# Causal attention: all projections ahead of the four periods, wider maxima and exponential units

## Chip, cores and metric

One Trainium2 chip (trn2), 8 cores, no communication between them. Two cores share each of four batch elements: both compute the first layer for all 512 tokens, and each the second for its own 256. The metric is device time of the slowest core, in microseconds (us). The engines are PE (TensorE, products), ACT (ScalarE), DVE (VectorE), POOL (GpSimd) and SP (SyncE, which here issues all DMAs).

## The reference, cut to what matters

Two blocks, each an adaptive layernorm, an attention and a second layernorm with a mixture of experts. The change lies in the first attention:

```python
# b = 4, t = 512, EMB = 128, HEADS = 16, d = 8; scale = d ** -0.25
q = (x @ Wq).reshape(b, t, h, d) * scale
k = (x @ Wk).reshape(b, t, h, d) * scale
v = (x @ Wv).reshape(b, t, h, d)
dot = jnp.einsum('bqhd,bkhd->bhqk', q, k)
dot = jnp.where(causal[None, None], dot, -jnp.inf)
attn = jax.nn.softmax(dot, axis=-1)
out = jnp.einsum('bhqk,bkhd->bqhd', attn, v).reshape(b, t, h * d)
return out @ Wo
```

After it come x + ga * attention, a layernorm, a mixture of 8 experts of which 2 are taken and a shared one (the MoE stage), then the second block with a relative attention of its own and a mixture of 64 experts.

## The kernel before, in words

The 16 heads go in four groups (NG = 4) of four (HG = 4). Heads of a group lie in four strips of 32 partitions; in a strip three parts hold rounded and residual values, so that products in fp32r reach fp32's precision, and one row holds the negated maximum. `NB` = 4 is the number of tiles of 128 tokens. A softmax is computed in two passes. In the first, `scores` makes queries x keys for a tile of 128 queries (row i of the triangle, up to 512 keys), adds the causal mask by a product with an identity, and DVE takes each row's maximum (`maximum`). The maxima are turned to the other layout by PE (`turn_maxima`) and added to the queries' stack by DVE (`add_maxima`, giving qmax). In the second pass `key_scores` makes keys x queries, already less the maximum, ACT takes the exponential (`exp`), and `values` multiplies by the values with a column of ones, which gives the sums; `copy_out` (ACT), `sums` (PE, a turn) and `normalise` (DVE) finish the group.

Ahead of both passes of a group: `project_queries` and `project_keys` (one fp32 product over 512 columns each, written to a bank of PSUM), `round_queries` and `round_keys` (ACT), `stack_queries` and `stack_keys` (DVE, which reads the rounded tile and the bank), and `pad_keys` (POOL): four copies of 32 partitions, one a head, into zeroed tiles `keys`. These lie in memory that the last mixture's weights take over later.

A unit of maxima is two heads and one row i, eight a group, with a bank of PSUM for each head; units use bank pairs 0, 1 and 2, 3 in turn, and a unit waits for the maximum of the unit two before it. A unit of exponentials is one head and one kind: kind 0 is key tile 0 (512 columns), kind 1 tiles 1 and 3 (384 + 128), kind 2 tile 2 (256): twelve a group, in banks 4 and 5 in turn, and each waits for the exponential of two units before.

Everything of this runs by an order written out by hand, the same on each engine: `before()`, then `body(p)` for five periods. In `before` groups 0 and 1 are projected and group 0's maxima taken, with three `keep_clock` products (idle ones, which only keep PE at work) after each unit. In period p PE turns the maxima of group p, starts the maxima scores of group p + 1 (which wait on `k_padded` for all of that group's keys), does the values of group p - 1, and then alternates key scores of p with scores of p + 1; between them stand the projections of group p + 2 (`more`, periods 0 and 1), both in bank 7, one behind the stack of the other. Engines take their instructions in order, so whatever stands behind a waiting one waits as well.

POOL takes, between the pads of one group and the next, `2 * PIECES` = 10 steps, that is 5 pieces, of `prepare_weights`: a piece is 512 columns of weights that come from memory through the two buffers of `raw`, cast to fp32r (L1902) and their residual (L1911). SP's `load_raw` issues the load of a buffer when the pieces of the load before the last are split. The last period (p = 4) has only the values, the sums and the turn of x (`turn_x`) in it; a table of ACT is loaded at its start.

Of the kernel before, what the change touches and what calls it, by code (L numbers as in the profile page):

```python
# [22 lines left out]
P = 128  # L23
# [12 lines left out]
HG = 4  # L36
# [369 lines left out]
def add_causal_attention(nc, ps, xT, xP, hT, vall, wqk, wv, output, gate, k, keys, selection, raw_split, start, background):  # L406
# [9 lines left out]
    with ExitStack() as ctx:  # L416
# [5 lines left out]
        key_bank = lambda g: ps[:, (6, 5, 7, 7)[g], :]  # L422
# [5 lines left out]
        NST = 3 * HG  # L428
# [20 lines left out]
        NS = 2 * NB  # L449
        score_banks = lambda s: (0, 1) if s % 2 == 0 else (2, 3)  # L450
        exp_bank = lambda u: ps[:, 4 + u % 2, :]

        def bank_of(u):

            pair, n = divmod(u, 6)
            return 2 * pair + n % 2, n // 2
# [6 lines left out]
        block = ctx.enter_context(nc.Block())  # L463

# [10 lines left out]
        def _(pe):  # L475
            def project_queries(g):
                if g >= 2:
                    pe.wait_ge(qmax_ready, g - 1)
                    pe.wait_ge(k_stacked, g)
                    pe.wait_ge(start["modulation"].ready, 1)  # L480
                pe.matmul(query_bank(g), wqk[:, 0, g, :], hT[:], start=True, stop=True).then_inc(query_done, 1)

            def project_keys(g):
                if g >= 2:
                    pe.wait_ge(q_stacked, g + 1)
                pe.matmul(key_bank(g), wqk[:, 1, g, :], hT[:], start=True, stop=True).then_inc(key_done, 1)

            def project_values():
                pe.wait_ge(k_stacked, 1)
# [4 lines left out]
            def scores(g, s):  # L494
                pair, i = divmod(s, NB)
# [6 lines left out]
                wait_past(pe, max_ready, g * NS + s - 1)  # L502
                w = max(i + 1, 2) * P
                tile = slice(i * P, (i + 1) * P)
                for n, bank in enumerate(score_banks(s)):
                    h = 2 * pair + n
                    if g == 0:
                        r = slice(h * QW, (h + 1) * QW)
                        pe.matmul(ps[:, bank, 0:w], qst[0][r, tile], kst[0][r, 0:w], start=True, stop=False, skip_group_check=True)
                    else:  # L510
                        pe.matmul(ps[:, bank, 0:w], qst[g % 2][:, tile], keys[g * HG + h][:, 0:w], start=True, stop=False, skip_group_check=True)
                for bank in score_banks(s):
                    mm = pe.matmul(ps[:, bank, tile], k["ident_bf"], k["causal_bf"], start=False, stop=True, skip_group_check=True)  # L513
                mm.then_inc(scores_ready, 1)

            def turn_maxima(g):
                pe.wait_ge(max_ready, NS * (g + 1))
                pe.wait_ge(k_stacked, min(g + 2, NG))
                if g == NG - 1:
                    pe.wait_ge(output.gated_ready, 1)  # L520
# [4 lines left out]
            def key_scores(g, u):  # L525
# [5 lines left out]
                wait_past(pe, exp_ready, g * NST + u - 1)  # L531
                h, kind = bank_of(u)
                bank = exp_bank(g * NST + u)
                for j, c in PARTS[kind]:
                    pe.matmul(bank[:, c:c + T - j * P], keys[g * HG + h][:, j * P:(j + 1) * P], qmax[:, j * P:T], start=(c == 0), stop=False, skip_group_check=True)
                for _, c in PARTS[kind]:
# [3 lines left out]
            def values(g, j):  # L540
# [3 lines left out]
                pe.wait_ge(exp_ready, NST * g + HALF + 2 * (kind_of[j] + 1))  # L544
# [22 lines left out]
            def idle_products(p, count):  # L567
                if p == NG:
                    keep_clock(pe, k, ps[:, 0, :], count)

            def before():
# [11 lines left out]
            def body(p):  # L583
                now, ahead, more, tail = p < NG, p + 1 < NG, p + 2 < NG, p > 0
# [10 lines left out]
                for u in range(NST):  # L595
# [4 lines left out]
                    if tail:  # L600
# [3 lines left out]
                        elif u == 4:  # L604
                            if p == NG:
                                turn_x()
                            sums(p - 1)
                            idle_products(p, 6)
# [12 lines left out]
        def _(act):  # L621
            def round_queries(g):
                act.wait_ge(query_done, g + 1)
                wait_past(act, q_stacked, g)
                act.copy(q_hi[:], query_bank(g)).then_inc(q_rounded, 1)

            def round_keys(g):
                act.wait_ge(key_done, g + 1)
                wait_past(act, k_stacked, g)
                act.activation(k_hi[:], key_bank(g), ACT.Identity, bias=k["one_row"], scale=1.0).then_inc(k_rounded, 1)  # L630

            def exp(g, u):
# [4 lines left out]
                w = WIDTHS[kind]  # L637
                act.activation(pT[:, (g * HG + h) % NPT, kind * T:kind * T + w], exp_bank(n)[:, 0:w], ACT.Exp, scale=SCALE).then_inc(exp_ready, 1)  # L638
# [17 lines left out]
            def body(p):  # L656
                now, more, tail = p < NG, p + 2 < NG, p > 0
                if p == NG:
                    load_table(act, k, ACT.Sqrt)
                for u in range(NST):  # L660
                    if now:
                        exp(p, u)
                    if u == 2 and tail:
                        copy_out(p - 1)
                    if u == 3 and more:
                        round_queries(p + 2)
                    if u == 6 and more:
                        round_keys(p + 2)
                    if u == 1 and p == 0:
                        copy_values()  # L670

# [3 lines left out]
        def _(ve):  # L675
            def stack_queries(g):
                ve.wait_ge(q_rounded, g + 1)
                wait_past(ve, scores_ready, NS * (g - 1))
# [1451 lines left out]
```

## Time and profile before

| | before |
|---|---|
| runs shown | 269.48 and 287.21 us, median 278.34 |
| profiled execution | 269.62 us |
| its span (slowest core) | 267.8 us; all cores 266.9 to 267.8 |
| PE busy | 251.0 us, 94% |
| DVE busy | 176.7 us, 66% |
| ACT busy | 145.1 us, 54% |
| POOL busy | 131.3 us, 49% |
| granted clock of TensorE | 1.000 on every core |

The page gives each engine's busy time over one execution. The causal attention, with its preparation, runs from about 10.7 to 81 us of the span, the MoE stage from about 88 to 133.

### The profile page before, as it was taken

To read this page: it belongs to the slowest core of one execution; us is meant where nothing else is said; L and a number is where in the kernel's file an instruction comes from. 1 tells how busy PE (TensorE), PEld (TensorE's weight loads), DVE (VectorE), ACT (ScalarE), POOL (GpSimd) and SP (SyncE) were. 2 spreads that over 40 slices of the span, in tenths; PEclk is the share of its full clock that TensorE was granted. 3 is DMA by queue.
4 is the path that set the end of the run, shared out by engine and by line. 5 is a ranking of instruction groups with operands and counts; after the bars stand their busy time and mean duration, and the time that the engine had idled before them with its cause. 6 is when DMAs were issued, how large, how long until landed. Compare 5 with 4: busy or idle time off the path is not lost. (4 is left out here: it accounts for less than half of the span.)

```text
span 267.8 us, 4902 instructions; the slowest of 8 cores (266.9 to 267.8 us)
## 1 busy us (share of the span) xinstructions
PE 251.0 (94%) x1700; PEld 189.7 (71%) x1700; DVE 176.7 (66%) x424; ACT 145.1 (54%) x271; POOL 131.3 (49%) x193
## 2 busy tenths in 40 slices
PE   8988889798999999999879999999999999799995
PEld 5646556556556678878656776789989885599994
DVE  1577763757126799999795686779858562582563
ACT  4540545535574565356615757756656566578900
POOL 9538968688911199940080387459857400100000
PEclk9999999999999999999999999999999999999999
DMA  5793312320200504000015400000000000000000
GB/s 137 166 253 104 84 76 78 121 81 6 85 0 0 149 10 153 24 2 1 0 39 166 170 0 0 4 0 2 0 5 0 2 0 2 0 2 0 1 0 22
DMA packets 6456, 13.03 MB, mean 49 GB/s; under 512 B 1696, under 2 KB 4000, under 8 KB 6304
## 3 DMA queue, kind: packets, MB, share of 16 engines
q1 hardware_dynamic: 6432, 12.72, 16.2%
q8 instruction: 14, 0.23, 0.4%
q14 instruction: 10, 0.08, 0.1%
HBM read 12.59 MB, written 0.13 MB: 47 GB/s over the span
## 5 line engine op out<-in xcount | busy, mean ns | idle before, releaser
L638 ACT ACTIVATE cau_pT<-ps 128x512 f32<-128x512 f32 (+1 forms) x48 | 24.4, 530 | 28.5 <-PE ps L537 28.1
L1214 DVE CUSTOM_DVE_ANT_0 ps<-ps,rel_diag 128x512 f32<-128x512 f32 x32 | 22.3, 700 | 15.4 <-PE ps L937 14.0
L698 DVE TENSOR_REDUCE cau_negmax<-ps 128x2 f32<-128x256 f32 (+3 forms) x32 | 25.6, 822 | 8.9 <-PE ps L513 8.7
L1118 ACT ACTIVATE rel_probs<-ps,rel_negmax 128x512 f32<-128x512 f32 x32 | 22.0, 691 | 11.7 <-DVE rel_negmax L1214 11.1
L67 PE MATMUL ps<-idle 128*128 128x256 bf16 x163 | 24.7, 291 | 2.7 <-DVE ln_modulated L368 1.2
L1123 ACT COPY rel_pT<-ps 128x512 f32<-128x512 f32 x31 | 18.1, 584 | 11.8 <-PE ps L1018 11.8
L1509 PE MATMUL ps<-h_hi,up_hi 128*128 128x512 f32 (+1 forms) x68 | 24.0, 353 | 0.0
L1911 POOL TENSOR_TENSOR up_lo<-raw,up_hi 128x512 fp32r<-128x512 f32 (+1 forms) x18 | 22.9, 1270 | 1.4
L1510 PE MATMUL ps<-h_lo,up_hi 128*128 128x512 f32 (+1 forms) x68 | 23.1, 340 | 0.0
L1511 PE MATMUL ps<-h_hi,up_lo 128*128 128x512 f32 (+1 forms) x68 | 23.1, 340 | 0.0
L67 PEld LDWEIGHTS ps<-idle 128*128 128x128 bf16 x163 | 16.6, 107 | 7.2 <-DVE ln_modulated L368 1.8
L1018 PE MATMUL ps<-const,rel_probs 128*128 128x128 f32 x128 | 19.2, 274 | 0.1
L1585 ACT CAST m_hid_hi<-m_hidden 128x512 fp32r<-128x512 f32 x17 | 10.6, 623 | 15.1 <-DVE m_hidden L1629 13.8
L983 PE MATMUL ps<-pe,rel_g 128*128 128x132 f32 x128 | 17.2, 276 | 0.0
L1687 PE MATMUL ps<-m_hidden,down 128*128 128x256 f32 x64 | 16.7, 383 | 0.0
L1018 PEld LDWEIGHTS ps<-const,rel_probs 128*128 128x128 f32 x128 | 14.6, 140 | 2.2 <-issue 0.5
L1755 DVE TENSOR_TENSOR m_hidden<-ps,m_acts 128x512 f32<-128x512 f32 x16 | 11.0, 691 | 7.6 <-PE ps L1706 6.3
L1609 DVE TENSOR_TENSOR m_hid_lo<-m_hidden,m_hid_hi 128x512 fp32r<-128x512 f32 x17 | 14.9, 877 | 1.3
L983 PEld LDWEIGHTS ps<-pe,rel_g 128*128 128x128 f32 x128 | 15.6, 190 | 0.1
L1509 PEld LDWEIGHTS ps<-h_hi,up_hi 128*128 128x128 f32 x68 | 12.8, 188 | 2.2 <-ACT m_acts L1597 0.3
L1369 POOL MEMSET r_stack<- 128x512 f32 (+1 forms) x2 | 0.8, 418 | 27.1 <-POOLq L194 27.1
L1511 PEld LDWEIGHTS ps<-h_hi,up_lo 128*128 128x128 f32 x68 | 12.8, 188 | 1.6
(311 smaller groups left out, 668.4 us busy)
## 6 DMA issues: line engine op xcount, KB each, us to landing
raw<-in_up SPq DMA_DIRECT2D x8, 512.0 KB, 4.5
down<-in_down SPq DMA_DIRECT2D x1, 2176.0 KB, 9.9
raw<-in_down SPq DMA_DIRECT2D x2, 512.0 KB, 4.4
const_own<-in_own SPq DMA_DIRECT2D x1, 522.0 KB, 5.3
wqk<-in_wqk SPq DMA_DIRECT2D x1, 512.0 KB, 5.9
raw<-in_pe SPq DMA_DIRECT2D x1, 512.0 KB, 3.9
raw<-in_wp SPq DMA_DIRECT2D x1, 512.0 KB, 4.8
wqk<-in_wqk SPq DMA_DIRECT2D x1, 384.0 KB, 4.6
```

The costliest lines, as they stand in the source:

```text
L67: pe.matmul(bank[:, 0:TQ], k["idle"][:, 0:P], k["idle"], start=True, stop=True, skip_group_check=True)
L638: act.activation(pT[:, (g * HG + h) % NPT, kind * T:kind * T + w], exp_bank(n)[:, 0:w], ACT.Exp, scale=SCALE).then_inc(exp_ready, 1)
L698: ve.tensor_reduce(negmax[:, i, col:col + QW + 1:QW], ps[:, first:first + 2, 0:(i + 1) * P], AX_X, ALU.max, negate=True).then_inc(max_read ...
L983: mm = pe.matmul(DIAG[:, i, m * REG:(m + 1) * REG], g32[n % 3][:, lo:lo + P], pe_32[:, m, keys], start=True, stop=True, skip_group_check=True)
L1018: tr = pe.transpose(bank[:, jj * TQ + i * P:jj * TQ + (i + 1) * P], probs[:, n % 2, i, j * P:(j + 1) * P], k["ident"])
L1118: act.activation(probs[:, n % 2, i, :], S(i), ACT.Exp, bias=negmax[:, n, i:i + 1], scale=-1.0).then_inc(exp_ready, 1)
L1123: act.copy(pT[:, n % NPT, 2 * half:2 * half + 2, :].rearrange("p j q -> p (j q)"), TURN).then_inc(copied, 1)
L1214: ve.tensor_tensor_reduce(S(i), S(i), diag_of(n, i), -1.0, -NEG, ALU.add, ALU.min, negmax[:, n, i:i + 1]).then_inc(max_ready, 1)
L1509: pe.matmul(out, w_hi, h_hi, start=True, stop=False, skip_group_check=True)
L1510: pe.matmul(out, w_hi, h_lo, start=False, stop=False, skip_group_check=True)
L1511: return pe.matmul(out, w_lo, h_hi, start=False, stop=True, skip_group_check=True)
L1911: pool.tensor_tensor(parts[n][1][:, to], src, rounded.bitcast(F32), ALU.subtract).then_inc(raw_split, 1)
```

## The change

1. The projections of groups 2 and 3 move from periods 0 and 1 to the preparation, in place of the idle products of four units. ACT copies their results from PSUM into memory that is free then: `kept`, two tiles in the second attention's wqk and two in `const_own`. ACT's rounding and DVE's stacks of these groups read the copies. The loads of these two tensors move from the head of the causal attention to the MoE stage, behind its first two loads of `raw`.
2. In groups 1 to 3 a unit of maxima for rows 0 and 1 holds all four heads, in one bank for row 0 and in two for row 1. Six units a group instead of eight.
3. Kind 2 of two heads becomes one unit with one exponential over 512 columns. Ten units a group instead of twelve.
4. Keys are stacked ahead of queries in groups 2 and 3, after the second and fourth units of maxima, and rounded after the second and fourth exponentials.
5. The period of the last group (`last_scores`) has an order of its own and four banks for exponentials (0, 3, 4, 5). The values of the group before, the gates' rows and the sums lie among the key scores, and the first values of the last group already stand ahead of the last key unit. The gates, `scale_weights` and the selection of x move there on DVE. In `end` the sums come ahead of the turn of x, with four idle products in place of six, and ACT's table is loaded behind them.

The core of the diff:

```diff
+        query_source = lambda g: query_bank(g) if g < 2 else start["kept"][2 * g - 4]
+        key_source = lambda g: key_bank(g) if g < 2 else start["kept"][2 * g - 3]
-        NST = 3 * HG
+        NST = 5 * HG // 2
-        NS = 2 * NB
+        FIRST_UNITS = tuple((i, pair) for pair in (0, 2) for i in range(NB))
+        units_of = lambda g: FIRST_UNITS if g == 0 else ((0, 0), (1, 0), (2, 0), (2, 2), (3, 0), (3, 2))
+        heads_of = lambda g, i: HG if g > 0 and i < 2 else 2
-        exp_bank = lambda u: ps[:, 4 + u % 2, :]
+        LAST = (NG - 1) * NST
+        exp_bank = lambda n: ps[:, 4 + n % 2, :] if n < LAST else ps[:, (0, 3, 4, 5)[(n - LAST) % 4], :]
 ...
             def project_queries(g):
-                if g >= 2:
-                    pe.wait_ge(qmax_ready, g - 1)
-                    pe.wait_ge(k_stacked, g)
-                    pe.wait_ge(start["modulation"].ready, 1)
+                if g == 2:
+                    pe.wait_ge(q_stacked, 1)
+                elif g == 3:
+                    pe.wait_ge(kept, 1)
 ...
-                for s in range(NS):
+                for s in range(len(FIRST_UNITS)):
                     scores(0, s)
-                    keep_clock(pe, k, ps[:, 7, :], 3)
+                    if s in (1, 4):
+                        project_queries(2 + s // 4)
+                    elif s in (2, 5):
+                        project_keys(2 + s // 4)
+                    elif s != 3:
+                        if s > 3:
+                            pe.wait_ge(kept, 3)
+                        keep_clock(pe, k, ps[:, 7, :], 3)
+
+            def last_scores(g):
+                turn_maxima(g)
+                values(g - 1, 0)
+                for u in range(NST):
+                    key_scores(g, u)
+                    if u == 1:
+                        values(g - 1, 1)
+                    elif u == 2:
+                        values(g - 1, 3)
+                    elif u == 3:
+                        values(g - 1, 2)
+                    elif u == 4:
+                        spread_gates()
+                    elif u == 5:
+                        sums(g - 1)
+                    elif u == 8:
+                        values(g, 0)
+
+            def end(g):
+                values(g, 1)
+                values(g, 3)
+                values(g, 2)
+                keep_clock(pe, k, ps[:, 0, :], 4)
+                sums(g)
+                turn_x()
 ...
-                    if ahead and u in (2, 4, 5, 6, 7, 8):
-                        scores(p + 1, (2, 4, 5, 6, 7, 8).index(u) + 2)
-                    if more and u == 3:
-                        project_queries(p + 2)
-                    if more and u == 6:
-                        project_keys(p + 2)
-                    if p == NG - 2 and u == 3:
-                        spread_gates()
+                    if ahead and u in (2, 4, 6, 7):
+                        scores(p + 1, (2, 4, 6, 7).index(u) + 2)
 ...
+                for g in (2, 3):
+                    act.wait_ge(query_done, g + 1)
+                    act.copy(query_source(g), query_bank(g)).then_inc(kept, 1)
+                    act.wait_ge(key_done, g + 1)
+                    act.copy(key_source(g), key_bank(g)).then_inc(kept, 1)
 ...
-                    if u == 2 and tail:
+                    if u == (4 if p == NG - 1 else 2) and tail:
                         copy_out(p - 1)
+                    if u == 1 and more:
+                        round_keys(p + 2)
                     if u == 3 and more:
                         round_queries(p + 2)
-                    if u == 6 and more:
-                        round_keys(p + 2)
 ...
-                if p == NG - 2:
+                if p == NG - 1:
                     ve.wait_ge(*start["flags"])
                     spread_gates()
-                if p == NG:
                     selection.select(ve)
-                for s in range(NS):
+                    scale_weights()
+                for s in range(len(units_of(1))):
                     if ahead:
                         maximum(p + 1, s)
-                    if p == NG - 2 and s == 5:
-                        scale_weights()
                     if p == 0 and s == 1:
                         start["modulation"].finish_rest(ve)
-                    if more and s == 2:
+                    if more and s == 1:
+                        stack_keys(p + 2)
+                    if more and s == 3:
                         stack_queries(p + 2)
-                    if more and s == 5:
-                        stack_keys(p + 2)
 ...
         def load_all(which):
             def run(sp):
-                for j in which:
+                for j in which[:2]:
                     load_raw(sp, j)
+                sp.dma_start(wqk[1][:], a["wqk1"].rearrange("p (m g n) -> p m g n", m=2, g=NG)).then_inc(attn_loaded[1], 16)
+                sp.dma_start(const_own[:], a["own"]).then_inc(attn_loaded[1], 16)
+                for j in which[2:]:
+                    load_raw(sp, j)
+                sp.wait_ge(attn_loaded[1], 48)
             return run
```

## Rows read from the trace of the kernel before

**Rows 1.** The page: its first line.

```profile
span 267.8 us, 4902 instructions; the slowest of 8 cores (266.9 to 267.8 us)
```

**Rows 2.** Stretches: length, busy of PE, PEld, DVE, ACT, POOL; clock, DMA share, GB/s.

```profile
14.30:23.40 9.10, 7.42 (x57) 4.07 (x57) 7.64 (x10) 2.18 (x3) 4.92 (x9) 1.00 0.82 242
...
53.12:66.75 13.63, 12.75 (x107) 8.36 (x107) 9.29 (x15) 6.43 (x13) 12.14 (x18) 1.00 0.13 41
66.75:80.60 13.85, 13.18 (x120) 7.76 (x120) 2.70 (x7) 8.86 (x17) 7.00 (x9) 1.00 0.13 43
```

**Rows 3.** DVE's timeline: start, duration, what it is [idle before <-releaser].

```profile
80.67 0.26 DVE L710 RECIPROCAL cau_recip<-ps 128x16 f32<-128x16 f32 x1 [5.54 <-PE ps L555]
...
96.11 1.18 DVE L1609 TENSOR_TENSOR m_hid_lo<-m_hidden,m_hid_hi 128x512 fp32r<-128x512 f32 x1
...
115.03 0.69 DVE L1609 TENSOR_TENSOR m_hid_lo<-m_hidden,m_hid_hi 128x512 fp32r<-128x512 f32 x1
```

**Rows 4.** POOL's timeline: pads (L766), pieces (L1902, L1911), rows (L145).

```profile
20.65 2.62 POOL L766 CAST up_hi<-cau_kst 32x512 fp32r<-32x512 f32 x4 [3.67 <-DVE cau_kst L687]
...
35.40 2.62 POOL L766 CAST up_lo<-cau_kst 32x512 fp32r<-32x512 f32 x4 [1.85 <-DVE cau_kst L687]
38.08 0.61 POOL L1902 CAST up_hi<-raw 128x512 fp32r<-128x512 f32 x1
...
48.20 0.61 POOL L1902 CAST pe_hi<-raw 128x512 fp32r<-128x512 f32 x1 [1.92 <-DMA raw<-in_pe]
...
51.20 2.62 POOL L766 CAST up_lo<-cau_kst 32x512 fp32r<-32x512 f32 x4 [1.03 <-DVE cau_kst L687]
...
96.81 0.96 POOL L1902 CAST up_hi<-raw 128x512 fp32r<-128x512 f32 x1
...
114.80 1.98 POOL L145 TENSOR_SCALAR rows_diag<-const,mod 128x128 f32<-128x128 f32 x3
```

**Rows 5.** PE's timeline: turns L522, scores L511, keys L535, values L547, gates L560.

```profile
23.40 0.66 PE L522 MATMUL ps<-const,cau_negmax 128*128 128x128 f32 x4 [0.99 <-DVE cau_negmax L698]
...
28.55 1.08 PE L481 MATMUL ps<-h,wqk 128*128 128x512 f32 x2
...
53.91 0.47 PE L511 MATMUL ps<-up_lo,cau_qst 128*128 128x256 f32 x2
...
56.50 0.51 PE L535 MATMUL ps<-cau_qmax,up_lo 128*128 128x512 f32 x1
...
56.89 0.48 PE L535 MATMUL ps<-cau_qmax,up_lo 128*128 128x512 f32 x1
...
58.59 0.60 PE L511 MATMUL ps<-up_lo,cau_qst 128*128 128x384 f32 x2
...
59.12 0.48 PE L535 MATMUL ps<-cau_qmax,up_lo 128*128 128x384 f32 x2
...
59.57 0.65 PE L560 MATMUL ps<-cau_wog,ones 128*128 128x256 f32 x2
...
60.61 0.71 PE L511 MATMUL ps<-up_lo,cau_qst 128*128 128x512 f32 x2
...
61.27 0.36 PE L535 MATMUL ps<-cau_qmax,up_lo 128*128 128x256 f32 x1
...
61.51 0.48 PE L511 MATMUL ps<-up_lo,cau_qst 128*128 128x256 f32 x2
...
66.75 0.61 PE L522 MATMUL ps<-const,cau_negmax 128*128 128x128 f32 x4
...
76.75 2.36 PE L547 MATMUL ps<-cau_pT,vall 128*32 128x512 f32 x32
...
127.69 0.81 PE L150 MATMUL ps<-rows_diag,ones 128*128 128x384 f32 x2
```

**Rows 6.** Groups of instructions, 10 to 82 us: DVE's longest maxima, and key stacks.

```profile
L698 DVE TENSOR_REDUCE cau_negmax<-ps 128x2 f32<-128x1024 f32 x8 | 9.8, 1222 | 0.1
...
L687 DVE SCALAR_TENSOR_TENSOR cau_kst<-cau_khi,const,ps 128x512 fp32r<-128x512 f32 x4 | 3.0, 746 | 2.0 <-ACT cau_khi L630 1.9
```

More of the change, by code:

```diff
@@ L463, in add_causal_attention, with keys_of @@
         block = ctx.enter_context(nc.Block())
+        def keys_of(g, h, count, lo, hi):
+            slab = keys[g // 2].rearrange("p (s t) -> p s t", t=T)
+            at = (g % 2) * HG + h
+            return slab[:, at:at + count, lo:hi] if count > 1 else slab[:, at, lo:hi]
         def periods(before, body):
@@ L501, in scores @@
                         pe.wait_ge(k_padded, HG * (g + 1))
[L502 to L506, printed above, removed]
+                wait_past(pe, max_ready, units_before(g) + s - 1)
+                tile, banks = slice(i * P, (i + 1) * P), score_banks(s)[:1 if g > 0 and i == 0 else 2]
+                w = max(i + 1, 2) * P if g == 0 else (i + 1) * P
@@ L507, in scores @@
+                per_bank = heads_of(g, i) // len(banks)
+                for n, bank in enumerate(banks):
+                    h, out = first + n * per_bank, ps[:, bank, 0:per_bank * w]
                     if g == 0:
                         r = slice(h * QW, (h + 1) * QW)
-                        pe.matmul(ps[:, bank, 0:w], qst[0][r, tile], kst[0][r, 0:w], start=True, stop=False, skip_group_check=True)
+                        pe.matmul(out, qst[0][r, tile], kst[0][r, 0:w], start=True, stop=False, skip_group_check=True)
@@ L510, in scores @@
                     else:
-                        pe.matmul(ps[:, bank, 0:w], qst[g % 2][:, tile], keys[g * HG + h][:, 0:w], start=True, stop=False, skip_group_check=True)
-                for bank in score_banks(s):
-                    mm = pe.matmul(ps[:, bank, tile], k["ident_bf"], k["causal_bf"], start=False, stop=True, skip_group_check=True)
+                        pe.matmul(out, qst[g % 2][:, tile], keys_of(g, h, per_bank, 0, w), start=True, stop=False, skip_group_check=True)
+                for bank in banks:
+                    diagonal = ps[:, bank, 0:per_bank * w].rearrange("p (h c) -> p h c", c=w)[:, :, tile]
+                    mm = pe.matmul(diagonal, k["ident_bf"], k["causal_bf"].unsqueeze(1).broadcast_to([P, per_bank, P]), start=False, stop=True, skip_group_check=True)
@@ L514, in scores @@
                 mm.then_inc(scores_ready, 1)
             def turn_maxima(g):
[L517 to L520, printed above, removed]
+                pe.wait_ge(max_ready, units_before(g + 1))
+                if g == 0:
+                    pe.wait_ge(kept, 3)
+                elif g == 1:
+                    pe.wait_ge(start["modulation"].ready, 1)
                 for i in range(NB):
@@ L530, in key_scores @@
                     pe.wait_ge(k_stacked, 2)
-                wait_past(pe, exp_ready, g * NST + u - 1)
+                if g < NG - 1:
+                    wait_past(pe, exp_ready, g * NST + u - 1)
+                elif u >= 2:
+                    pe.wait_ge(exp_ready, LAST + max(u - 3, 0))
                 h, kind = bank_of(u)
                 bank = exp_bank(g * NST + u)
-                for j, c in PARTS[kind]:
-                    pe.matmul(bank[:, c:c + T - j * P], keys[g * HG + h][:, j * P:(j + 1) * P], qmax[:, j * P:T], start=(c == 0), stop=False, skip_group_check=True)
-                for _, c in PARTS[kind]:
+                pieces = [(h, j, c) for j, c in PARTS[kind]] if kind < 2 else [(h + m, 2, m * 2 * P) for m in range(2)]
+                for head, j, c in pieces:
+                    pe.matmul(bank[:, c:c + T - j * P], keys_of(g, head, 1, j * P, (j + 1) * P), qmax[:, j * P:T], start=(c == 0), stop=False, skip_group_check=True)
+                for _, _, c in pieces:
                     mm = pe.matmul(bank[:, c:c + P], k["ident_bf"], k["future_bf"], start=False, stop=True, skip_group_check=True)
@@ L695, in maximum @@
                     ve.wait_ge(zeroed, 1)
-                first = score_banks(s)[0]
-                col = 2 * pair * QW + MAXROW
-                ve.tensor_reduce(negmax[:, i, col:col + QW + 1:QW], ps[:, first:first + 2, 0:(i + 1) * P], AX_X, ALU.max,
+                bank, heads, w = score_banks(s)[0], heads_of(g, i), (i + 1) * P
+                src = ps[:, bank:bank + (1 if g > 0 and i == 0 else 2), 0:w if heads == 2 else (HG * P)]
+                if heads == HG:
+                    src = src.rearrange("p b (h c) -> p (b h) c", c=w)
+                col = h * QW + MAXROW
+                ve.tensor_reduce(negmax[:, i, col:col + (heads - 1) * QW + 1:QW], src, AX_X, ALU.max,
                                  negate=True).then_inc(max_ready, 1)
```

82 lines of the change are left out of this document (44 added, 38 removed).

## The prediction, on record before the changed kernel ran

> **What bounds the kernel now.** I read the page first: a span of 267.8 us [rows 1]. Then the stretches of the head: the granted clock of TensorE (PE) is 1.00 in each, the 2.4 GHz level [rows 2]. The page's chain of waits reaches back only through the last expert stage, so for the head of the kernel the stretches and the timelines count. The causal attention has a preparation and four periods, one for each group of four heads. From the turn of one group's maxima to the next, the first two last 29.72 us together (23.40 to 53.12), the third 13.63 [rows 2]; the fourth, from 66.75 to the last division at 80.67, 13.92 [rows 2, 3]. PE is busy 12.75 of the third's 13.63, so fewer products there should shorten it, if nothing else ends later.
>
> GpSimd is what else can. In a period it splits five pieces of weights and then pads four heads' keys, and the next group's maxima scores wait for the pads. Its timeline [rows 4]: the pads of group 1 end at 23.27; ready for those of group 2 at 33.55 (35.40 less 1.85 of idle); the next piece at 38.08; a wait of 1.92 for a load; last piece done at 50.17 (51.20 less 1.03); pads of group 3 from 51.20 to 53.82. The scores of group 3 start at 53.91 [rows 5]: they already stand behind GpSimd. Its slack is 1.85 and 1.03 us, in which it waited for late keys, and no more.
>
> **The change, part by part.** *Projections of groups 2 and 3* leave periods one and two. Each is 1.08 us of busy [rows 5], some 0.85 of it issue. In the preparation each stands in place of three idle products, which were some 0.4: 4 x 0.45 = 1.8 more, less 0.4 for one unit that loses its idle products and gets no projection. In those 9.1 us PE is idle 1.7 and DVE, which takes the maxima, is busy 7.64 [rows 2]. Bounds: 0, if all fits the idle, and 1.4. I take the middle, +0.7, so the first turn comes at 24.1 in place of 23.40 [rows 5]. Of this the key stack of group 1, on which its pads wait, sees 0.4 (bounds 0 and 1.0), as it stands in the middle of the units. ACT's four copies of 0.6 fill its empty time (2.18 busy of 9.1 [rows 2]); without that cover each would cost its 0.6.
>
> *The DMAs.* wqk1 and own, 1 MB, move behind the first two loads of the MoE stage. At worst these loads take twice as long, 4 to 5 us more, and GpSimd's splits are as late; the rows that it makes after them from 114.80 to 116.8 are read at 127.69 [rows 4, 5], 11 us after they are ready: nothing. On SP's queue the following load waits for splits anyway, and the attention that reads both tensors is further off still. In the first phase less traffic gains nothing, since no instruction of periods one to four waited for these two.
>
> *Periods one and two* lose the projections, the waits of one bank for queries and keys in turn, two of eight maxima units and two of twelve exponentials. Of DVE's maxima those over 1024 elements take 1.22 and weigh most [rows 6]; two smaller pairs merge, which I count as nothing. The walk of the third period below gives 11.8 from turn to turn; with the two stacks of DVE, 0.75 each [rows 6] and half of them in its gaps, the second is 12.4, and the first, which has the modulation's small steps and no values of an earlier group, 11.9: 5.4 less than the 29.72 of before. The scores of group 2 could start 0.4 behind the second turn, at 24.1 + 11.9 + 0.4 = 36.4.
>
> *But the pads are not there.* GpSimd's own work is unchanged. From 23.27 (end of the pads of group 1) to 53.82 are 30.55 us; without the slack of 1.85 and 1.03, but with 0.2 for the handovers, 27.9. From 23.27 + 0.4 this puts the pads of group 2 at 36.7, 0.3 behind PE, and those of group 3 at 51.5, while PE is ready at 36.7 + 12.4 = 49.1. GpSimd is the bound here, and the second half of what these periods gain stays with PE as idle time.
>
> *The source of the stacks.* The stacks of groups 2 and 3 now read both tensors from SBUF; before, one came from PSUM. The same kind of DVE operation in the expert stage takes 0.69 where GpSimd leaves it alone and 1.18 beside a cast, and the cast 0.96 for 0.61 [rows 3, 4]. Bounds for GpSimd: 0 and 4 x 0.35 = 1.4. I take three collisions, 1.0, because the last stack falls near GpSimd's wait for its load. The pads then end at 52.5, the scores start at 52.6: **1.3 us** early. Bounds: 2.4 (no collision), 0.4 (four, and the key stack of group 1 late by 1.0 less what its gaps take).
>
> The row shows a stretch of 0.35. The Trainium skill ("SBUF — State Buffer", Who interferes with whom) says that a DVE instruction with two SBUF inputs and a GpSimd instruction that reads SBUF shut each other out for a whole instruction. The trace agrees that they collide, but not on the size. What it would give at full length is rival (b).
>
> *The third period,* by the starts in [rows 5]. Before, from the scores at 53.91 to the end of the sums at 60.61 are 6.70, and 6.14 from there to the next turn. After, the first two units are 0.48 and 0.75 where two of 0.42 stood (estimates, from 0.66 for two products of 512 columns with their masks), +0.4; the gates' product leaves, -0.3; one kind 2 unit holds two heads, 0.45 for 0.24, +0.2: 7.0. From there PE issues 0.53, 0.38, 0.38, 0.65, 0.43, 0.65, 0.43 and 0.45, together 3.9; the last maximum, queued on DVE behind another of 1.22, ends 0.5 later: 4.4. Together 11.4 for 12.84: **1.4 us**, bounds 0.8 (one 0.6 wait for ACT comes back) and 2.0 (the last maximum is hidden).
>
> *The fourth period.* Before: keys to 76.75, all products of values 2.36, x turned, sums, division at 80.67, 13.92 behind the turn [rows 3, 5]. Its keys went at 0.65 a unit, as two banks wait for each other. With four banks PE is the bound: turn 0.54, values of group 2 2.4, keys 4 x 0.38 + 4 x 0.43 + 2 x 0.45 = 4.1, gates 0.3, sums 0.4, first values of group 3 0.95, switches between kinds 0.5, and 0.5 in which the sums wait for ACT's copy, now behind the fifth exponential: 9.7. Remaining values 1.5, latency and copy 0.8, sums to division 0.65: 12.7. **1.2 us**, bounds 0.6 and 1.8. Turning x (1.0) now follows the sums, beside the division (0.9): **-0.1**. The gates, x's selection and scale_weights move onto DVE here, which is busy 2.70 of 13.85 [rows 2]; only the group's division of before, needed by the first values of group 3, stands behind them, and it is ready 0.3 ahead.
>
> Sum: 1.3 + 1.4 + 1.2 - 0.1 = **3.8 us**. The profiled execution took 269.62 around a span of 267.8 [rows 1]; the runs shown are 269.48 and 287.21, median 278.34, and the profiled one stands with the lower. 269.6 - 3.8 = **265.8**. Bounds together 1.7 to 6.1: 263.5 to 267.9.
>
> **The rivals.** *(a) All of PE's gain comes out,* as if the pads were early: scores of group 3 at 49.2, 4.7 early, with the rest 7.2: 262.4. For: PE's share. Against: [rows 4], whose work nothing shortens. 10%.
>
> *(b) The stacks stop GpSimd for their whole length:* 4 x 0.75 = 3.0 in place of 1.0, the scores 0.7 late: 269.6 - (2.5 - 0.7) = 267.8. For: both sides grow in [rows 3, 4]. Against: the cast grew by 0.35 only. 10%. This is the outcome by the rule of the skill named above.
>
> *(c) The stall costs the clock.* PE now idles for 2 to 3 us ahead of group 3's scores; the longest idle of PE in these rows is 0.99 [rows 5], so none shows what the clock does in one three times as long. At 1.2 GHz through the third period its 10.9 us of products double: 265.8 + 10.9 = 276.7, slower than before. It decides from 3.8 us of products at the lower level. Against: 1.00 in every stretch [rows 2], through all the waits there. 6%.
>
> The forecast keeps 74%.
>
> **How the numbers follow.** The forecast's bounds and (b) hold 84%; with something lost at the edges, 263.0 to 268.2 holds eight in ten. 2% is 5.4 us, about what a measurement of this kernel tells from no change. Faster than 264.2 are (a) and a fifth of the forecast: 0.26. Slower by over 2% is (c), 0.06. Within: 0.68.
>
> **What would show it.** The pads of group 3 should end at 52 to 53, and PE's wait before the scores of group 3 be 1.5 us or more, ended by GpSimd, whose only idle is the load. From there to the turn 11.4, the fourth period near 12.7 with exponentials some 0.5 apart. The stacks of groups 2 and 3 should take over 0.8 where they meet a cast, and the cast 0.9. The clock should stay 1.0. The forecast is wrong if PE's wait is under 0.5 (a), the pads end after 53.8 (b), a stretch shows less than 1.0 (c), or the stages after the attention have other lengths.

## The result, and the profile after

The changed kernel takes 268.91 us (median), the one before 269.75; the ratio of comparable runs is 0.9968, 95% interval 0.9959 to 0.9977. Both kernels have executions of 287 us and more with a whole die at a lower clock; the ratio leaves them out. Forecast were 265.8, in 263.0 to 268.2. It is faster by less than a quarter of what was forecast (0.8 of 3.8), and the time lies 0.7 above the range.

The cores of the profiled execution:

```profile
core 0: 267.1 us, clock 0.986
core 1: 266.3 us, clock 0.986
core 2: 264.8 us, clock 0.992
core 3: 266.9 us, clock 0.986
core 4: 265.5 us, clock 0.992
core 5: 262.8 us, clock 1.000
core 6: 266.7 us, clock 0.986
core 7: 263.0 us, clock 1.000
```

Before, all eight stood at 266.9 to 267.8 and a clock of 1.000. Now the two cores that kept it, 5 and 7, are 4.8 us faster than themselves before, and the others end 1.8 to 4.1 behind core 7; not all of that is the clock, as shown below. In the other 32 executions, 256 spans, those at 1.00 have a median of 263.3, those at 0.99 to 0.998 of 265.5, those under 0.99 of 266.8. The kernel's time is that of its slowest core. In 29 of the 32 one core at least was under 0.99, and in all 32 the slowest core was below 1.00.

The page of the slowest core, core 0, shows the place, its clock in 40 slices of 6.7 us:

```profile
PEclk9999999869999999999999999999999999999999
```

It is 0.8 and 0.6 in the eighth and ninth slice, 47 to 60 us, and full elsewhere. In stretches of one us (columns as in [rows 2], the clock is the third number from the end):

```profile
50.00:51.00 1.00, 0.01 (x1) 0.00 (x0) 0.69 (x1) 0.00 (x0) 0.87 (x3) 1.00 0.01 4
51.00:52.00 1.00, 0.00 (x0) 0.00 (x0) 0.00 (x0) 0.00 (x0) 0.94 (x2) 0.63 0.00 0
52.00:53.00 1.00, 0.79 (x3) 0.51 (x3) 0.00 (x0) 0.00 (x0) 0.86 (x3) 0.50 0.00 0
...
57.00:58.00 1.00, 1.00 (x9) 0.19 (x1) 0.00 (x0) 0.00 (x0) 0.91 (x1) 0.50 0.30 119
```

PE does next to nothing from 50 to 52, and inside that idle stretch the granted clock falls to 0.50, the 1.2 GHz level. It is still there in the stretch that begins at 57. The stall stands between the turn of group 2's maxima and the scores of group 3; PE's timeline of core 0, which answers to [rows 5]:

```profile
24.47 0.66 PE L539 MATMUL ps<-const,cau_negmax 128*128 128x128 f32 x4 [0.99 <-DVE cau_negmax L754]
...
49.35 0.66 PE L539 MATMUL ps<-const,cau_negmax 128*128 128x128 f32 x4 [0.71 <-DVE cau_negmax L754]
52.21 0.76 PE L526 MATMUL ps<-up_lo,cau_qst 128*128 128x512 f32 x1 [2.21 <-issue]
...
54.67 3.21 PE L568 MATMUL ps<-cau_pT,vall 128*32 128x512 f32 x16
...
66.31 0.65 PE L539 MATMUL ps<-const,cau_negmax 128*128 128x128 f32 x4 [0.55 <-DVE cau_negmax L754]
```

And of core 7, which kept its clock:

```profile
23.99 0.65 PE L539 MATMUL ps<-const,cau_negmax 128*128 128x128 f32 x4 [0.99 <-DVE cau_negmax L754]
...
48.83 0.66 PE L539 MATMUL ps<-const,cau_negmax 128*128 128x128 f32 x4 [0.69 <-DVE cau_negmax L754]
51.11 0.47 PE L526 MATMUL ps<-up_lo,cau_qst 128*128 128x512 f32 x1 [1.62 <-issue]
...
52.44 1.71 PE L568 MATMUL ps<-cau_pT,vall 128*32 128x512 f32 x16
...
62.47 0.66 PE L539 MATMUL ps<-const,cau_negmax 128*128 128x128 f32 x4 [0.55 <-DVE cau_negmax L754]
```

The same sixteen products of values take 3.21 on core 0 and 1.71 on core 7. From the scores to the next turn are 14.10 against 11.36: 2.7 us for the clock. Another 1.1 is the later end of the stall: core 0 began its first period 0.5 later (24.47 against 23.99), and GpSimd waited 1.55 for the load before the pads against 0.93. POOL's timeline on core 0, for [rows 4]:

```profile
32.05 0.89 POOL L1960 CAST up_hi<-raw 128x512 fp32r<-128x512 f32 x1
34.36 2.98 POOL L820 CAST up_lo<-cau_kst 32x512 fp32r<-32x512 f32 x4
...
43.66 0.89 POOL L1960 CAST up_hi<-raw 128x512 fp32r<-128x512 f32 x1
47.47 0.61 POOL L1960 CAST pe_hi<-raw 128x512 fp32r<-128x512 f32 x1 [1.55 <-DMA raw<-in_pe]
49.49 2.62 POOL L820 CAST up_lo<-cau_kst 32x512 fp32r<-32x512 f32 x4
```

The pads of groups 2 and 3 wait for no key stack any more. Those of group 3 end at 49.49 + 2.62 = 52.11, the scores start at 52.21: PE's sequencer waits for GpSimd, which the view calls "issue". GpSimd's only idle between 24 and 52 us is the load's.

### The profile page after: what moved, and what is told of

The parts are those of the page before. It is cut to its first block and busy times, and to the rows that moved or that the text cites. A ratio compares the mean times of both kernels' runs of the same rounds, so it can differ in the third digit from the quotient of the medians.

```text
span 267.1 us, 4788 instructions; the slowest of 8 cores (262.8 to 267.1 us)
## 1 busy us (share of the span) xinstructions
PE 249.5 (93%) x1653; PEld 185.5 (69%) x1653; DVE 179.0 (67%) x418; ACT 145.4 (54%) x267; POOL 133.0 (50%) x193
## 5 line engine op out<-in xcount | busy, mean ns | idle before, releaser
L686 ACT ACTIVATE cau_pT<-ps 128x512 f32<-128x512 f32 x40 | 22.7, 600 | 27.4 <-PE ps L558 27.4
L754 DVE TENSOR_REDUCE cau_negmax<-ps 128x2 f32<-128x768 f32 (+5 forms) x26 | 24.7, 974 | 11.2 <-PE ps L529 11.1
L67 PE MATMUL ps<-idle 128*128 128x256 bf16 x146 | 22.3, 296 | 2.6 <-DVE ln_modulated L368 1.2
L1563 PE MATMUL ps<-h_hi,up_hi 128*128 128x512 f32 (+1 forms) x68 | 24.1, 355 | 0.0
L67 PEld LDWEIGHTS ps<-idle 128*128 128x128 bf16 x146 | 15.2, 109 | 7.6 <-issue 2.0
L1960 POOL CAST up_hi<-raw 128x512 fp32r<-128x512 f32 (+1 forms) x18 | 13.5, 752 | 1.8 <-DMA raw<-in_up 0.2
## 6 DMA issues: line engine op xcount, KB each, us to landing
down<-in_down SPq DMA_DIRECT2D x1, 2176.0 KB, 10.9
```

The lines of the kernel that those rows point to most:

```text
L67: pe.matmul(bank[:, 0:TQ], k["idle"][:, 0:P], k["idle"], start=True, stop=True, skip_group_check=True)
L686: act.activation(dst, src, ACT.Exp, scale=SCALE).then_inc(exp_ready, 1)
L754: ve.tensor_reduce(negmax[:, i, col:col + (heads - 1) * QW + 1:QW], src, AX_X, ALU.max, negate=True).then_inc(max_ready, 1)
L1563: pe.matmul(out, w_hi, h_hi, start=True, stop=False, skip_group_check=True)
```

## The experiments

Theory A: the second bound (GpSimd's late pads) makes PE idle, the idle costs the granted clock, and the clock takes back most of the gain. Theory B: the clock falls because of the load on the cores, whatever PE does in the stall. Theory C: the gain was never there. All ratios are to the kernel before on the same chip.

**Idle products in the stall.**

```diff
+                if p == NG - 2:
+                    keep_clock(pe, k, ps[:, 0, :], 12)
                 if ahead:
                     scores(p + 1, 0)
```

> The changed kernel with 12 idle products (about 0.14 us each, 1.7 together) between the turn of group 2's maxima and the scores of group 3, where PE stood idle 1.62 to 2.25 us. Theory A (the idle stretch costs the clock, the clock costs the time): the granted clock is 1.00 on all cores, the stall is filled with idle products and not longer, and the slowest core's span goes to what the undisturbed cores showed, 262.8 to 263.2, up to 264 with the spread of the loads: a ratio to before of 0.980 to 0.986. Theory B (the clock falls for the load of the cores, whatever PE does in that stretch): more products change nothing or make it worse, ratio 0.995 to 1.00 with clocks near 0.986 still. Theory C (the gain was never there, and the cores at 1.00 were ahead for another reason): ratio near 0.997.

Measured: 0.9871 (0.9855 to 0.9888), spans 262.7 to 264.7. On core 7, the slowest, the stretch around the stall and the period behind it:

```profile
49.00:52.00 3.00, 1.97 (x16) 1.56 (x16) 0.96 (x2) 0.34 (x1) 2.75 (x5) 1.00 0.09 38
52.00:62.00 10.00, 9.81 (x83) 5.84 (x83) 5.22 (x8) 4.69 (x9) 8.87 (x14) 1.00 0.17 54
```

The clock is 1.00 through both, and on every core from 23 to 82 us. Only products whose results nobody reads were added, and the kernel is 1% faster than without them. B predicted 0.995 or more and falls; so does C. The ratio is 0.001 above the range that I gave A; the slowest core still waits 0.90 behind its twelve products.

**Pads of group 3 one piece earlier.**

```diff
-                for _ in range(2 * PIECES):
+                pieces = PIECES if g < NG - 1 else PIECES - 1
+                for _ in range(2 * pieces):
                     next(tasks, None)
-                pool.wait_ge(raw_split, PIECES * (g - 1))
+                pool.wait_ge(raw_split, PIECES * (g - 2) + pieces)
                 pad_keys(g)
```

> The changed kernel with the pads of group 3 one piece of weights earlier in GpSimd's order (after four pieces and not five), so that they fall where GpSimd waited for its load. They should end near 48.5, before PE is ready at 49.2. Theory A: the stall is gone (under 0.3), the clock 1.00, and the scores of group 3 start 1.5 to 2 us earlier than on the undisturbed core of the changed kernel (51.1): span 261 to 262, ratio 0.973 to 0.980. Theory B: the time moves by the 2 us of the stall alone, clock still below 1.00, ratio 0.988 to 0.992. Rival (DVE's maxima end the second period anyway and the following scores wait for them): pads earlier but the ratio no better than that of the filled kernel, 0.980 to 0.986.

Measured: 0.9779 (0.9765 to 0.9794), 264.07 us, spans 261.0 to 262.0. POOL and PE of its slowest core, core 6:

```profile
45.62 2.98 POOL L820 CAST up_lo<-cau_kst 32x512 fp32r<-32x512 f32 x4
```

```profile
49.09 0.66 PE L539 MATMUL ps<-const,cau_negmax 128*128 128x128 f32 x4 [0.81 <-DVE cau_negmax L754]
49.50 0.48 PE L526 MATMUL ps<-up_lo,cau_qst 128*128 128x512 f32 x1
```

The pads end at 48.60, inside what had been the wait for a load, and the scores follow the turn after 0.41 with no wait. Against the filled kernel that is the stall itself, 2.4 us in the medians. The clock in 23 to 76 us is 1.00 on all cores. The rival that DVE would end the period anyway falls: DVE did set the turn, but at 49.09.

**The stall made longer, in the changed kernel and in the one before.** GpSimd writes the pads of group 3 twice, 2.6 us more of its work.

```diff
+                if g == NG - 1:
+                    pool.wait_ge(k_stacked, g + 1)
+                    for h in range(HG):
+                        r = slice(h * QW, (h + 1) * QW)
+                        pool.tensor_copy(keys_of(g, h, 1, 0, T)[r, :], kst[g % 3][r, :].bitcast(F32)).then_inc(padded_once, 1)
+                    pool.wait_ge(padded_once, HG)
                 pad_keys(g)
```

> The changed kernel with GpSimd writing the pads of group 3 twice, 2.6 us more of its work, so that PE's stall grows from about 2 to about 4.6 us. Theory A: every core's clock falls for some us after the stall (means near 0.985 on all eight, none at 1.00); the time grows by the 2.6 us plus what the cores that kept the clock lose, ratio 1.005 to 1.015. Theory B or C: the time grows by 2.6 alone, ratio about 1.006, and some cores stay at 1.00.

Measured: 1.009 (1.0056 to 1.0124). The stall was 4.61 to 5.42 us. In the profiled execution all eight cores fell, to means of 0.981 to 0.987; over the five executions 39 of 40 values were at or below 0.987 and one was 0.994, none at 1.00. The interval holds the 1.006 of B and C too, so it is the clocks that speak for A here, and not the time.

> The kernel before with the pads of group 3 written twice, which puts a stall of 2.0 to 2.6 us ahead of the scores of group 3 there too, with nothing else of the change in it. Theory A: the clock falls on some of the cores as in the changed kernel, and the time grows by 2.6 plus 2 to 4: ratio 1.015 to 1.025. Theory B (the load of the changed kernel is what throttles): the clock stays 1.00, ratio 1.008 to 1.010.

Measured: 1.0188 (1.0173 to 1.0203), 5.2 us for 2.6 of work. Its slowest core, core 5, by PE's timeline and in stretches:

```profile
56.41 0.77 PE L511 MATMUL ps<-up_lo,cau_qst 128*128 128x256 f32 x2 [2.90 <-issue]
...
58.13 3.21 PE L547 MATMUL ps<-cau_pT,vall 128*32 128x512 f32 x16
```

```profile
54.00:56.00 2.00, 0.00 (x0) 0.00 (x0) 1.05 (x3) 0.00 (x0) 1.81 (x4) 0.65 0.00 0
56.00:60.00 4.00, 3.59 (x20) 1.92 (x24) 1.12 (x2) 0.00 (x0) 3.54 (x6) 0.50 0.11 10
60.00:62.00 2.00, 2.00 (x15) 0.48 (x7) 0.00 (x0) 0.07 (x1) 1.83 (x3) 0.64 0.73 242
```

The kernel before has none of the change in it, and a stall in the same place makes the same picture: the values take 3.21, and the stretches amount to nearly 7 us at 0.50. All eight cores fell, to means of 0.987 to 0.994. With this the link from stall to clock is shown in both directions: filled or removed, the clock stays; made, it falls.

**What each part is worth.** First the kernel before with the early pads alone (the edit above).

> The kernel before with the early pads of group 3 alone. Theory A (the second bound was the key stack there, GpSimd's order is worth something only after the projections have moved): GpSimd waits about 5 us for the key stack of group 3 and pads at the same 51.2, its pieces end near 77 and still ahead of the attention's end; ratio 0.998 to 1.002. Rival (GpSimd's order was the whole gain of the kernel with early pads): ratio below 0.99.

Measured: 0.9996 (0.9981 to 1.0011); the pads wait 4.89 us for their key stack (core 1). GpSimd's order alone is worth nothing as long as the projections stand in the periods. The next three start from the kernel with early pads, 0.978.

*Projections back inside the periods* (no `kept`, key and query source the bank; the idle products of the preparation and the order of before for rounding and stacks come back with them):

```diff
-        query_source = lambda g: query_bank(g) if g < 2 else start["kept"][2 * g - 4]
+        query_source = lambda g: query_bank(g)
 ...
+                    if more and u == 3:
+                        project_queries(p + 2)
+                    if more and u == 6:
+                        project_keys(p + 2)
```

> The changed kernel with early pads, but the projections of groups 2 and 3 back inside periods one and two, in bank 7 and with the order of before for rounding and stacking; wider units and the last period's new order stay. The change of projections is then what this loses. Theory A (the moved projections carry most of the gain): the key stack of group 3 comes at 47 to 50, the pads behind it at 50 to 52.6, the scores of group 3 at about the same; ratio 0.984 to 0.992. Rival (the wider units are what shortens the periods): ratio below 0.981.

Measured: 0.9991 (0.9968 to 1.0015), a miss: all of the gain is gone. On core 5 PE's timeline, and the stretches behind it:

```profile
51.76 0.66 PE L534 MATMUL ps<-const,cau_negmax 128*128 128x128 f32 x4 [0.80 <-DVE cau_negmax L741]
53.41 0.47 PE L524 MATMUL ps<-up_lo,cau_qst 128*128 128x512 f32 x1 [1.00 <-issue]
```

```profile
54.00:55.00 1.00, 1.00 (x5) 0.32 (x3) 0.69 (x1) 0.00 (x0) 0.94 (x1) 0.65 0.00 0
55.00:56.00 1.00, 1.00 (x9) 0.27 (x12) 0.82 (x1) 0.00 (x0) 0.94 (x2) 0.50 0.00 0
```

The pads are late again, behind the key stack, and on this core the clock fell behind two waits of 0.80 and 1.00 with a short turn between them. Cores 1 and 7 show the same two waits and kept 1.00, so such a pair is not enough by itself; what tells these cores apart stays open. The two that kept it have spans of 265.3: by these the projections are worth some 3.7 us against the 261.6 of the early pads, and the rest is the clock.

*Eight units of maxima in every group*, scores among the keys after units 2 to 7:

```diff
-        units_of = lambda g: FIRST_UNITS if g == 0 else ((0, 0), (1, 0), (2, 0), (2, 2), (3, 0), (3, 2))
+        units_of = lambda g: FIRST_UNITS
-        heads_of = lambda g, i: HG if g > 0 and i < 2 else 2
+        heads_of = lambda g, i: 2
```

> The changed kernel with early pads and eight maxima units of two heads in every group, as before; the rest stays. Theory A (DVE's maxima end each of the first three periods): per group 0.16 less from the unit over 1024 elements and 0.15 from the one over 512 come back, and two more handovers between PE and DVE: 0.3 to 1.0 us a group for three groups, 1 to 3 us, ratio 0.982 to 0.989. Rival (PE's products alone set the periods, and the columns are nearly the same): ratio within 0.002 of that of the kernel with early pads, 0.978.

Measured: 0.9973 (0.9952 to 0.9994), another miss, beyond theory A's 1 to 3 us. PE's timeline on core 5, where the clock stayed:

```profile
37.90 0.66 PE L539 MATMUL ps<-const,cau_negmax 128*128 128x128 f32 x4 [0.48 <-DVE cau_negmax L754]
...
47.52 0.51 PE L526 MATMUL ps<-up_lo,cau_qst 128*128 128x256 f32 x2 [1.16 <-DVE cau_negmax L754]
51.65 0.66 PE L539 MATMUL ps<-const,cau_negmax 128*128 128x128 f32 x4 [0.48 <-DVE cau_negmax L754]
```

The first three periods are 13.94, 13.75 and 13.54 (from turns at 23.96, 37.90, 51.65 and 65.19), against 12.70, 12.26 and 11.78 with wide units (24.13, 36.83, 49.09, 60.87): 1.2 to 1.8 us a group on this core, though the elements that DVE reads are the same. In the second period PE waits 1.16 for a maximum at the fifth unit. The 1.2 of the first period is something else, as another core shows. The query stack of DVE and a residual of GpSimd start within 0.03 us of each other. DVE's and POOL's timelines on core 5:

```profile
32.52 1.85 DVE L732 SCALAR_TENSOR_TENSOR cau_qst<-cau_qhi,const,wqk 128x512 fp32r<-128x512 f32 x1
32.54 1.28 POOL L1970 TENSOR_TENSOR up_lo<-raw,up_hi 128x512 fp32r<-128x512 f32 x1
```

and on core 7:

```profile
32.64 0.74 DVE L732 SCALAR_TENSOR_TENSOR cau_qst<-cau_qhi,const,wqk 128x512 fp32r<-128x512 f32 x1
32.67 1.84 POOL L1970 TENSOR_TENSOR up_lo<-raw,up_hi 128x512 fp32r<-128x512 f32 x1
```

Where DVE lost (cores 1, 2, 3 and 5) PE then waited 1.12 to 1.14 for a maximum; where GpSimd lost (cores 0, 4, 6 and 7) it did not, and the first period is 12.80 to 12.82, only 0.1 more than with wide units. So the units themselves are worth 0.1 in the first period and 1.5 and 1.8 in the second and third. On core 1 the clock fell in such a wait, of 1.12:

```profile
34.00:35.00 1.00, 0.02 (x1) 0.02 (x1) 1.00 (x3) 0.50 (x1) 0.94 (x2) 0.82 0.76 311
35.00:36.00 1.00, 1.00 (x5) 0.69 (x5) 0.53 (x1) 0.00 (x0) 0.87 (x3) 0.50 0.01 4
```

The places of the scores among the keys are mine here, and PE takes row 0 over 256 columns and not 128, so a part of the 1.5 and 1.8 may belong to these; the kernel before shows 13.63 for the third period with its own. With most cores at a clock of 1.00 and spans near 265.5, against 261.6, the loss is mostly not the clock's.

*The last period in the order of before*, two banks, gates and selection of x back in their places:

```diff
-        exp_bank = lambda n: ps[:, 4 + n % 2, :] if n < LAST else ps[:, (0, 3, 4, 5)[(n - LAST) % 4], :]
+        exp_bank = lambda n: ps[:, 4 + n % 2, :]
 ...
-                if p >= NG - 1:
-                    last_scores(p) if p < NG else end(p - 1)
-                    return
```

> The changed kernel with early pads and the last period in the order of before, with two banks of exponentials, the gates and x's selection back where they were; wider units stay. By my forecast of 1.2 us for that period this loses 1.2 (ratio 0.982), of which the merged exponentials keep a part; by the trace of the changed kernel on its undisturbed core (13.25 us against 13.92) it loses 0.7 or less, ratio 0.979 to 0.981. If the four banks are worth what the 0.15 a unit promise, 1.5 us and more: 0.984.

Measured: 0.9802 (0.9767 to 0.9838). It lost 0.6 us in medians, but the interval holds 0.9779 too, so only the traces tell where. The fourth period lasts 13.23 on core 5 (turn at 61.24, division at 74.47), against 13.26 with the new order (60.87 to 74.13). The content differs: the old order has the turn of x (1.0) ahead of the sums, the new one the gates' product (0.3) among the keys. The third period is 12.55 for 11.78, since the gates' product and `scale_weights` stand there again.

**The wait for ACT in the last period.** In the new order PE waits 0.38 for the copy of group 2's values ahead of the sums. The copy goes behind the fourth exponential:

```diff
-                    if u == (4 if p == NG - 1 else 2) and tail:
+                    if u == (3 if p == NG - 1 else 2) and tail:
                         copy_out(p - 1)
```

> The kernel with early pads, with ACT's copy of group 2's values in the last period behind the fourth exponential and not the fifth. PE waits 0.38 for that copy ahead of the sums there. If that wait is on the path, the time falls by 0.3 to 0.4 us against the kernel with early pads run beside it (ratio lower by 0.001 to 0.0015). If the exponential that now comes later, or DVE's selection of x, takes the wait's place, no difference.

> The kernel with early pads again, as the one to compare with and for a closer interval: ratio 0.976 to 0.980, no core below a clock of 1.00 between 23 and 76 us.

This pair gives no ratio. On core 2, at a clock of 1.00, the fourth period fell from 13.25 to 12.66. The same two kernels again:

> The kernel with early pads and ACT's copy one exponential sooner, again, since the last pair had one die at a lower clock in stages behind the attention. There the undisturbed die showed the fourth period at 12.66 us against 13.2 and spans of 260.5 to 261.0 against 261.1 to 261.6. If that holds for the slowest core too: 0.5 to 0.6 us under the kernel with early pads, ratio near 0.976.

> The kernel with early pads, beside it on the same chip: ratio 0.977 to 0.979.

Measured: 0.9747 (0.9724 to 0.9769), 263.38 us, and 0.9763 (0.974 to 0.9785), 263.91. The intervals overlap; the medians are 0.5 apart, and so are the fourth periods of the profiles: 61.15 to 73.81 is 12.66 here, 13.25 with the later copy. The gain is more than the 0.38 of the wait: the sums already come 0.54 sooner behind the turn (6.52 for 7.06). Forecast were 0.3 to 0.4, so that was too low. DVE's two divisions with the sooner copy:

```profile
68.31 0.26 DVE L766 RECIPROCAL cau_recip<-ps 128x16 f32<-128x16 f32 x1 [0.32 <-PE ps L576]
73.81 0.26 DVE L766 RECIPROCAL cau_recip<-ps 128x16 f32<-128x16 f32 x1 [4.85 <-PE ps L576]
```

This kernel has the lowest median of the study, 2.5% under the kernel before.

## Why the prediction was wrong, point by point

*That GpSimd becomes the bound: right, and the size near.* On core 0 the pads end at 52.11 (forecast 52.5), the scores start at 52.21 (52.6), PE idles 2.21 (2 to 3). But times from the start of the span shift by up to 0.9 from core to core and execution to execution. A fixed point is the start of group 0's pads. On core 7, before and after:

```profile
14.37 2.61 POOL L766 CAST up_hi<-cau_kst 32x512 fp32r<-32x512 f32 x4 [3.12 <-DVE cau_kst L687]
```

```profile
13.69 2.61 POOL L820 CAST up_hi<-cau_kst 32x512 fp32r<-32x512 f32 x4 [3.12 <-DVE cau_kst L740]
```

From there to the end of group 3's pads are 39.45 before (to 53.82) and 37.32 after (to 51.01) on core 7, 39.44 and 37.95 on core 0. So the term of 1.3 us is 2.1 on core 7 and 1.5 on core 0. The 0.6 between them is the load's wait, 0.93 and 1.55. It differs by core and execution; my sum took that of one row, 1.92.

*The clock: the step that failed.* The forecast put the cost of the granted clock at nothing: "the clock should stay 1.0". I saw the stall, had no row that told what such an idle does, and gave the loss 6%, with a price for the whole third period. It happened in all 32 executions on the slowest core, and its price was 2.7 us of that period on core 0 (14.10 for 11.36), far less than 10.9, since the lower level lasted nearly 7 us and not the period. Where it did not happen, the forecast sum holds: 263.3 is 4.1 under the median span of 267.4 before, for a forecast of 3.8. That the terms add up so well is in part luck, as the next points show. That the clock was 1.00 through waits of 0.99 said nothing of a wait of twice that. With no row for it the case was open both ways, and an even chance with half the period (5.4, which gives 271) would have moved the upper bound to 271. The slowest of eight cores sets the time, so a loss that may hit each core weighs nearly as one that hits all; I did not count that. Nor does a measurement of this kernel need 5.4 us to tell a change, as I wrote: this one told 0.3% from nothing, with an interval of 0.18%.

*The third period: right.* 11.36 on core 7, forecast 11.4, before 12.84. *The first:* 12.70 on core 7 (23.99 to 36.69), forecast 11.9; *the second:* 12.14, forecast 12.4. The first was mis-sized by 0.8; the bound of GpSimd hid it.

*The fourth: mis-sized.* 13.25 on core 7 (62.47 to 75.72), forecast 12.7. The wait for ACT's copy, counted at 0.5, was 0.38. PE's own work was counted too low: the values of group 2, cut into four parts, are 2.7 there for 2.4, and the key units with their switches 5.0 for 4.6. The order as a whole gained nothing up to the division (13.26 for 13.23), though it moved the turn of x behind the division. With two banks PE does wait for exponentials, 0.27, 0.20 and 0.19 on core 5, so the four banks have a use, but the new order spends that and more elsewhere.

*The preparation: mis-sized, and a match by luck.* The first turn comes at 23.99 on core 7, forecast 24.1. But from group 0's pads to it are 9.03 before and 10.30 after: the moved projections cost 1.3 us and not 0.7 (core 0: 9.05 and 10.31), and all of core 7 merely began 0.7 sooner in this execution. *The loads* moved to the MoE stage cost nothing, as forecast: from the last division to the end are 187.3 us on core 7 after and 187.1 before.

*The wider units:* I counted the merged maxima as nothing for themselves, though the walk of the third period held them. They are worth 0.1, 1.5 and 1.8 us in the three periods, by the experiment with eight units. DVE reads the same elements there, so handovers between PE and DVE are a likely cause, but the places of the scores changed too and no run separates the two.

*The lock: I looked at one side only.* DVE's timeline on core 0:

```profile
28.65 1.26 DVE L106 TENSOR_SCALAR mod_size<-mod 128x2 f32<-128x2 f32 x1
...
30.69 1.78 DVE L740 SCALAR_TENSOR_TENSOR cau_kst<-cau_khi,const,wqk 128x512 fp32r<-128x512 f32 x1
```

A key stack that took 0.75 [rows 6] now takes 1.78. It starts at 30.69, right behind the start of GpSimd's residual at 30.64 (1.28 long, to 31.92), and ends at 32.47, 0.55 after that; GpSimd's next cast, begun at 32.05, shows 0.89 for 0.61. The Trainium skill ("SBUF — State Buffer", Who interferes with whom) says that the side that issues first keeps the shared ports for its whole instruction. The trace agrees: the stack lost about as much as the residual had left, 1.0 of 1.23. The two start times of a row do not tell the winner when they are 0.03 apart, as the run with eight units shows. I had said that the size did not agree, since I looked at what the cast lost. The loser was mostly DVE: GpSimd lost 0.28, 0.36 (pads 2.98 for 2.62) and 0.28, 0.9 in all, as the 1.0 of the forecast. DVE lost 1.0 on the stack and 1.1 on a small operation of the modulation, beside the residual of 28.59. That may be the 0.8 by which the first period exceeded its forecast; no run isolates it. Rival (b) had the loser wrong.

## What to carry to other kernels

When an edit takes work off the busiest engine, find the next releaser and count how long the first engine will now stand idle: here 2.2 us of idle on TensorE cost another 2.7 in the period behind it, and with many cores the slowest one decides. If the stall can't be removed, idle products in it are cheap (here worth 1%); better is to move the late producer's step to where that producer waits anyway, which turned 0.3% into 2.2% here. Judge such a kernel by core and by granted clock before judging its median, and measure a stage from an event inside the core's own run, not from the start of the span.

## What the runs showed of the hardware that was not expected

- The granted clock fell from 1.00 to 0.50 inside a stall of 2.21 us and came back only nearly 7 us later. On equal code the cores differed: core 4 waited 2.25 and lost less (0.992) than core 0 after 2.21 (0.986), and cores 5 and 7 kept 1.00 after 1.62. In other kernels waits of 0.80 and 1.00 around a turn, or one of 1.12 that ended 3.2 after one of 0.65, were followed by the lower level on some cores and not on others with the same waits. What decides is not shown.
- A DVE operation on 2 columns took 1.26 us, for 0.15 in the kernel before, beside a GpSimd instruction of 1.29 that had started 0.06 ahead.
- With starts 0.03 us apart either side may lose: in the kernel with eight units DVE's stack took 1.85 for 0.74 on four cores, and GpSimd's residual 1.84 or 1.85 for 1.28 on the other four. Only where DVE lost did PE wait, 1.1 us.
- Of two neighbouring changes (projections moved, wider units) either one taken back cost almost the whole gain: 0.9991 and 0.9973 against 0.9779, a part of it through the clock.
